# Layer 0: the epsilon add moves to GpSimd, the keys are squared last, the second sum is copied ahead of the queries' split, and the experts' gates are copied first

## What was changed

In a turn of layer 0's attention, GpSimd now adds epsilon to the variance itself, from a tile `eps` filled once, and it makes the keys' low parts before it squares the keys. VectorE copies the second weighted sum (`keep_pv(b, 1)`) ahead of the split of the queries, and normalises the last batch's output (`norm_y`) two steps later. In the experts ScalarE copies the gates before the projected context instead of after.

```diff
+        eps = s.sb("eps", [P, TPB])
 (GpSimd)
+            e.memset(eps[:, :], EPS).then_inc(m.filled, 1)
+            e.wait_ge(m.filled, 5)
 ...
             def finish(b):
+                e.wait_ge(m.y_stats, 2 * TPB * b + 2 * TPB)
+                e.tensor_tensor(yvar[:, :], mv[:, :, 1], eps[:, :], ALU.add).then_inc(m.yvar_ready, 1)
                 e.wait_ge(m.yvar_ready, b + 1)
                 e.tensor_tensor(yrstd[:, :], yvar[:, :], g.neg_half[:, 0:TPB], ALU.pow).then_inc(m.yrstd_ready, 1)
 ...
                     square_q(b + 1)
                     q_norms(b + 1)
+                    k_low(b + 1)
                     square_k(b + 1)
-                    k_low(b + 1)
 (VectorE, y_statistics)
-                e.wait_ge(m.y_stats, 2 * TPB * b + 2 * TPB)
-                e.tensor_scalar(yvar[:, :], mv[:, :, 1], EPS, None, ALU.add).then_inc(m.yvar_ready, 1)
 (VectorE, turn)
                     if n == 7:
                         divide(b, 0, 0)
+                        keep_pv(b, 1)
                         if after:
                             split_q(b + 1)
-                        if before:
-                            norm_y(b - 1)
-                    if n == 8:
-                        keep_pv(b, 1)
                     if n == 9 and after:
                         keep_kS(b + 1, 0, 0)
                         clamp_k(b + 1)
+                    if n == 9 and before:
+                        norm_y(b - 1)
 (ScalarE, experts)
+                if x == 7 and more:
+                    keep_gates(c + 1)
                 if n in VIS_SLOTS:
                     keep_vis(VIS_SLOTS.index(n))
 ...
-                if x == 7 and more:
-                    keep_gates(c + 1)
```

## The program it belongs to

```python
def _L0_xattn_ref(query, key, value, Wq, bq, Wk, bk, Wv, bv, Wo, bo, ln_gamma, ln_beta):
    Qp = query @ Wq + bq
    K = _l2norm(key @ Wk + bk)
    V = value @ Wv + bv
    Q = _l2norm(Qp)
    # 16 heads of 8 features
    scores = jnp.einsum('bhqd,bhkd->bhqk', Q, K) * SCALE
    attn = jax.nn.softmax(scores, axis=-1)
    out = jnp.einsum('bhqk,bhkd->bhqd', attn, V)
    out = out.transpose(0, 2, 1, 3).reshape(B, Nq, EMBED_DIM)
    x = out @ Wo + bo + Qp
    return (x - mu) / jnp.sqrt(var + LN_EPS) * ln_gamma + ln_beta

def _L0_ffn_ref(x, ln_g, ln_b, rW, rb, W1, b1, W2, b2):
    z = _layernorm(x, ln_g, ln_b)
    w = normalised_top_2(softmax(z @ rW + rb))
    hid = jax.nn.gelu(jnp.einsum('bth,ehf->btef', z, W1) + b1, approximate=False)
    outs = jnp.einsum('btef,efh->bteh', hid, W2) + b2
    return x + jnp.sum(outs * w[..., None], axis=2)
```

## Baseline

| | |
|---|---|
| time, median of 3 runs | 1448.45 us (1447.54 to 1449.8) |
| span of the profiled execution | 1450.7 us |
| PE busy | 1374.7 us (95%) |
| DVE busy | 1000.6 us (69%) |
| ACT busy | 945.3 us (65%) |
| POOL busy | 743.7 us (51%) |
| mean granted TensorE clock | 0.984 |

### Profiler output for the unedited kernel

One profiled execution on the slowest core, in us unless ns is written; L12 is line 12 of the kernel. 1 busy time (PEld: TensorE's weight loads), 2 busy tenths in 40 slices (PEclk: granted clock), 3 DMA queues, 4 the chain that ended last, 5 costly groups with the idle time before them and its releaser, 6 DMA issues. The chain is left out here.

```text
span 1450.7 us, 30070 instructions
## 1 busy us (share of the span) xinstructions
PE 1374.7 (95%) x9799; PEld 1008.5 (70%) x9799; DVE 1000.6 (69%) x2375; ACT 945.3 (65%) x1951; POOL 743.7 (51%) x763
## 2 busy tenths in 40 slices
PE   7999989998998989999998998999999999999998
PEld 5555548897665867777775777677777777777766
DVE  6877846677657667777776566576767767677683
ACT  4787776775666556666664465576766667676663
POOL 5455641111752146666655576465656556565642
PEclk9999999999999999999999999899999999999999
DMA  6300000000001300000001000000000000000002
GB/s 172 82 0 0 1 15 16 1 1 1 1 1 48 88 0 2 2 0 0 0 0 37 1 0 2 0 1 1 1 0 0 0 0 0 0 0 0 1 6 83
DMA packets 31517, 20.57 MB, mean 14 GB/s; under 512 B 9569, under 2 KB 29000, under 8 KB 31432
## 3 DMA queue, kind: packets, MB, share of 16 engines
q1 hardware_dynamic: 31204, 19.38, 4.8%
q10 hardware_dynamic: 228, 0.10, 0.0%
HBM read 18.42 MB, written 1.05 MB: 13 GB/s over the span
## 5 line engine op out<-in xcount | busy, mean ns | idle before, releaser
L2354 POOL TENSOR_TENSOR arena<-arena,l3a_rinv 128x512 f32<-128x512 f32 x256 | 258.9, 1040 | 205.8 <-DVE l3a_rinv L2735 205.4
L2631 ACT ACTIVATE arena<-l3a_scores_ps,l3a_nmax 128x512 f32<-128x512 f32 x256 | 174.7, 685 | 118.5 <-DVE l3a_nmax L2729 118.5
L2354 POOL TENSOR_TENSOR arena<-arena,l2a_rinv 128x512 f32<-128x512 f32 x128 | 129.4, 1040 | 96.1 <-DVE l2a_rinv L2735 95.2
L2729 DVE TENSOR_REDUCE l3a_nmax<-l3a_scores_ps 128x2 f32<-128x1024 f32 x128 | 156.0, 1219 | 19.5 <-PE l3a_scores_ps L2427 19.4
L874 ACT ACTIVATE l0a_prob<-l0a_scores_ps,l0a_k_scale 128x1024 f32<-128x1024 f32 x128 | 135.5, 1112 | 35.2 <-PE l0a_scores_ps L724 34.5
L2440 PE MATMUL l3a_turned_ps<-const,arena 128*128 128x128 f32 x1024 | 144.7, 274 | 3.0 <-DVE l3a_probT L2741 1.6
L2741 DVE COPY l3a_probT<-l3a_turned_ps 128x512 f32<-128x512 f32 x128 | 88.5, 691 | 80.6 <-PE l3a_turned_ps L2440 80.4
L2440 PEld LDWEIGHTS l3a_turned_ps<-const,arena 128*128 128x128 f32 x1024 | 119.3, 141 | 26.1 <-issue 8.5
L2451 PE MATMUL l3a_work_ps<-l3a_probT,l3a_v 128*64 128x256 f32 x1024 | 125.3, 387 | 2.3 <-DVE x_tokens L2756 1.6
L2631 ACT ACTIVATE arena<-l2a_scores_ps,l2a_nmax 128x512 f32<-128x512 f32 x128 | 87.4, 686 | 56.4 <-DVE l2a_nmax L2729 56.4
L2451 PEld LDWEIGHTS l3a_work_ps<-l3a_probT,l3a_v 128*64 128x64 f32 x1024 | 69.4, 137 | 52.8 <-issue 24.0
(11 more groups left out here) (768 smaller groups left out, 3609.4 us busy)
## 6 DMA issues: line engine op xcount, KB each, us to landing
l1f_w<-in_L_ffn_w SPq DMA_DIRECT2D x16, 256.0 KB, 2.7
arena<-in_ctx SPq DMA_DIRECT2D x4, 384.0 KB, 5.4
w_l_w<-in_L_ffn_W SPq DMA_DIRECT2D x1, 1024.0 KB
arena<-in_L_ffn_W SPq DMA_DIRECT2D x16, 64.0 KB, 1.8
out_x<-x_tokens SPq DMA_DIRECT2D x8, 128.0 KB, 1.9
x_tokens<-in_x SPq DMA_DIRECT2D x1, 896.0 KB, 7.5
const<-in_constants SPq DMA_DIRECT2D x1, 525.0 KB
w_l_wo<-in_L_xattn_Wo SPq DMA_DIRECT2D x1, 512.0 KB
```

The costliest lines, as they stand in the source:

```text
L2354: e.tensor_tensor(prob[n][:, :], prob[n][:, :], bcast(rinv[:, n:n + 1], [P, S]), ALU.mult).then_inc(m.prob_ready, 1)
L2631: e.activation(prob[at][:, :], bank(u), ACT.Exp, bias=nmax[:, at:at + 1], accum_out=rsum[:, at:at + 1]).then_inc(m.exp_ready, 1)
L2729: e.tensor_reduce(nmax[:, at:at + 2], sps[:, i * 1024:(i + 1) * 1024].rearrange("p (h k) -> p h k", h=2), AX.X, ALU.max, negate=True).then ...
```

## Expected

The prediction took a VectorE chain that TensorE waits for, lengthened by GpSimd, to bound layer 0's attention. Gains of 5.4 (middle batches), 1 (last batch) and 1.5 us (experts) sum to about 8: 1440.5 us, range 1435.5 to 1446.5.

## On the chip

Faster: a run takes 0.98% less time than it did.

The changed kernel takes 1435.26 us (median of 4 runs, 1434.62 to 1435.66) against 1449.12 us before: a ratio of 0.9902, 95% interval 0.9886 to 0.9919, or 13.9 us less. It is faster, as forecast, by more than the 8 us that the sum gave, and the time lies just under the range.

A forecast was written before the change was run, and what follows sets the result against it.

The forecast's parts named there:

- who waits for whom: Layer 0's attention, middle batches: TensorE sets the pace but waits for a gapless VectorE chain, two operations lengthened by GpSimd; 1.15 us wait.
- 0.9 us for a middle batch: Layer 0's attention: net gain estimated for each of six middle batches, 5.4 us in all.
- a wait for the second weighted sum: Middle batches: a VectorE wait for the second sum comes back, about 0.2 us, against the gain.
- charged the split of the queries for the square: Middle batches: the queries' split is held by GpSimd's square, which now runs 1.04 us later.
- the last batch, 1 us: Last batch of layer 0's attention: a gain of about 1 us.
- the experts, 1.5 us: Experts: early gates copy shortens TensorE's 2.55 us wait by about 0.7 us; with a possible clock gain, 1.5 us counted.
- the 2.5 us that the forecast named: Experts, behind TensorE's wait at the gates: some 2.5 us more saved if the shorter wait keeps the clock up.
- strongest case for no gain: GpSimd's late operations hold the split's cast as the epsilon add did, later output delays its updates; 1449 us; within 0.2%: 0.15.

## Afterwards

### Why the prediction came out too small

**The cause of the gain.** The forecast was a gain of about 8 us; measured are 13.9. The main cause is that VectorE comes 2.0 us earlier to the copy of the transposed keys out of PSUM (`keep_kS`) in each middle batch. From the start of the attention output's add to that copy it took 6.10 us before (103.01 to 109.11) and takes 4.05 us now (98.77 to 102.82); TensorE transposes the queries behind it and makes the scores, and ScalarE's wait for those falls from 1.74 to 0.20 us. A middle batch takes 1.65 us less, 21.11 instead of 22.76. With ScalarE's gap down to 0.20 us the rest of the 2.0 us has nothing left to shorten there: TensorE's next weights now wait 0.20 us for ScalarE.

**Right: who waits for whom.** The prediction said that a chain of VectorE work bounds the middle batches, lengthened by GpSimd running beside it. The runs bear that out. The epsilon add on two columns took 1.28 us where GpSimd's low parts ran beside it and 0.42 us where, with the square last, they were nearly over. The normalising of the output took 0.60 us late and 1.44 us early, and putting it early again in the changed kernel cost 6 us (1441.2 us). The Trainium skill, in "SBUF — State Buffer", section "Who interferes with whom", has VectorE and GpSimd sharing one pair of ports, held by whichever comes first for its whole instruction while the other is blocked; on VectorE's side it counts copies, casts and scalar operations that run in a two-port mode, and operations with two SBUF inputs against a GpSimd operation that reads SBUF. This case's traces agree: before the change the epsilon add, begun 1.14 us behind GpSimd's low parts, ended 0.03 us after them (105.56 and 105.53).

**Wrong: 0.9 us for a middle batch, the term that carries most of the miss.** The forecast counted 5.4 us for six batches; they gave 9.9 (8.3 us over five whole periods, 113.6 to 105.3 us, and 1.5 for the sixth, up to the output's add in the last turn). Of the 2.0 us on VectorE's list the forecast had the epsilon add (1.2 us, measured 1.3) and a wait for the second weighted sum (0.2 us forecast, 0.33 measured). It then charged the split of the queries for the square that now runs beside it, about 0.1 us by its sum. The split did meet the square, but only its first operations, at 0.70 us instead of 0.48; its cast and subtraction escaped GpSimd's residual copies and fell from 0.80 and 1.11 us to 0.43 and 0.69, so the split is 0.58 us shorter (1.88 instead of 2.46). And the forecast gave no price to the move of the normalising, which now stands behind the keys' copy. Counted from start to start, the reciprocal comes 1.32 us earlier for want of the epsilon add, the second sum's copy takes 0.38 us more, the split 0.58 less, and the normalising's 0.52 are gone: -1.32 + 0.38 - 0.58 - 0.52 is -2.04, of 2.05 in all.

**Wrong: what the parts are worth by themselves.** The forecast priced the parts one by one, as if they added. With VectorE's new order alone a middle batch gained 0.04 us and the kernel 2.5 us, nearly all of it in the last batch; with GpSimd's two parts alone 0.47 us and 3.8 us; together a batch gains 1.65 us. The square's move, which the forecast counted as an earlier start of the low parts, is worth nothing in company: with it undone the changed kernel takes 1435.5 us against 1435.3, since the cast, though 1.54 us long again, still ends when the attention output arrives. The epsilon add's move is worth 0.3 us a batch once the square is last (1436.6 us and a period of 21.42 us with it undone). With the new order either of the two is nearly enough; with neither of them the order gains nothing in the middle batches.

**Wrong in size: the last batch, 1 us.** It gave 3.5 us up to its last exponential, of which 0.7 went again behind it. From the attention output's add in the last turn to the last exponential it is 8.2 us (181.69 to 189.87) instead of 11.7 (192.46 to 204.12). The second sum's copy no longer stands behind a normalising that waited 3.03 us for GpSimd's power, which had come to stand at the end of its weight splits; TensorE's wait of 1.88 us for it is gone. The forecast had no price for the clock: behind that wait it was 0.50 (1.2 GHz) from 200 to 204 us, and in the changed kernel it is 1.00 there and falls later, at a mean of 0.66 from 195 to 200 us, before the first gates, where the 0.7 us are lost. With VectorE's new order alone the stretch also took 8.2 us. With the gates alone, whose attention is as before, it took 10.9, so some 0.7 us of this gain can differ from one execution to another.

**Half right: the experts, 1.5 us.** The copy of the third chunk's gates comes 0.7 us earlier and shortens TensorE's wait by that (2.55 to 1.89 us), as forecast. A clock that stays up is worth more than the 2.5 us that the forecast named: to the fourth chunk's gates it is then 30.5 us, against 33.4 in the kernel before. But it does not follow the shorter wait: it still fell to 0.50 in the changed kernel's profile (32.0 us), and in the profile with GpSimd's two parts alone it stayed up behind the longer wait. So 0.7 us is shown; with the gates alone the kernel was 2.0 us faster, by an interval that holds both.

**The sum.** 9.9 for the middle batches, 2.8 for the last (3.5 less the 0.7 given back) and 0.7 in the experts make 13.4 us, against 13.9 measured; the 0.5 us between them is not placed, and it is less than what the clock moves from one profile to another (0.7 us in the last batch). The forecast's strongest case for no gain, that GpSimd's late operations hold the split as long as the add did and that its updates come late, did not come about: the split's cast took 0.43 us, and the scales that ScalarE needs for the next batch were ready at 108.89, ahead of their use at 109.58.

### What to carry to other kernels

When two engines slow each other, do not price a reorder by the one wait it removes: lay both engines' lists side by side, shift one by the time that is gained, and read which long operations it now meets and which it escapes. Put what nobody waits for, here the output's normalising, behind the operation that the bottleneck does wait for; that was worth 6 us, where an instruction taken off the list was worth about 1.4. And parts that open the same way do not add: one of them may be worth nothing beside the other, and each little without the order that uses the room.

### What the runs showed of the hardware

Which of two clashing operations is slow went by which started first, within hundredths of a microsecond. In the kernel before, in the five whole middle batches the square of the keys started 0.04 to 0.06 us ahead of VectorE's cast, and the cast took 1.54 us; for the last batch's keys the cast came 0.04 us first (the timeline of the kernel before):

```profile
169.46 0.69 DVE L989 CAST l0a_k_stacked<-l0a_k_rows 128x1024 fp32r<-128x1024 f32 x1
169.50 1.55 POOL L487 TENSOR_TENSOR arena<-l0a_k_rows 128x512 f32<-128x512 f32 x1 [0.27 <-DVE l0a_k_rows L978]
```

The cast is as quick as in the changed kernel, where nothing runs beside it, and the square takes 1.55 us instead of 1.04. In the changed kernel GpSimd's residual copy pays in the same way, 1.04 us instead of 0.61, behind VectorE's subtraction that started 0.12 us before it. GpSimd's power on two columns, which the changed kernel's trace has at 0.69 us, held no such operation: the 0.43 us cast of the queries ran wholly beside it (101.75 to 102.18, the power from 101.67 to 102.36).

TensorE's clock fell or stayed up behind one and the same wait, from run to run: behind 1.89 us at the gates it fell in three profiles and stayed at 1.00 in two, behind 2.55 us it fell in two and stayed up in one. What it costs is seen at one place, from the third chunk's gates to the fourth's: 30.5 us without a fall, 32.0 and 33.4 with a shorter and a longer one. A gain that rests on such a fall, part of the last batch's too, can't be read from one pair of profiles.
